# A two-layer graph kernel: one k|v|q table, its preparation spread over other queues, and a PSUM operand for the masks and weights of the first loop

### Which function is being tuned?

```python
# first layer (N = 6250, H = 8 heads of DH = 16)
q = (X @ Wq).reshape(N, H, DH); k = (X @ Wk).reshape(N, H, DH); v = (X @ Wv).reshape(N, H, DH)
scores = jnp.einsum('ehd,ehd->eh', q[dst], k[src]) / jnp.sqrt(jnp.float32(DH))
m = jax.ops.segment_max(scores, dst, num_segments=N)
ex = jnp.exp(scores - m[dst])
denom = jax.ops.segment_sum(ex, dst, num_segments=N)
alpha = ex / (denom[dst] + 1e-09)
agg = jax.ops.segment_sum(alpha[:, :, None] * v[src], dst, num_segments=N)
h1 = _layer_norm(X + agg.reshape(N, D) @ W0, ln1_g, ln1_b)
ff = jax.nn.relu(h1 @ fc1_w + fc1_b) @ fc2_w + fc2_b
x = _layernorm(x + _layer_norm(h1 + ff, ln2_g, ln2_b))
...
# second layer: two weight sets, one for each half of the edges
m = jnp.concatenate([x[src], edge_attr, req_e], axis=-1)
h = jax.nn.relu(m @ W1 + b1) @ W2 + b2
h_in, h_out = ...  # segment_sum(h, dst) of the two halves
x = _layernorm(x + jax.nn.relu(((1.0 + eps) * x + h_in + h_out) @ Wu + bu))
```

### Which lines change?

The two tables become one, with a row of k|v|q for each node; a group is stored by one DMA instead of two, and source numbers are multiplied by three so that a gather still takes k|v of a node. The message table holds both messages of a node side by side and is also stored by one DMA per group. The copies of the edge columns (before on SyncE's queue) and the loads of the weights (before on ScalarE's queue) are issued on GpSimd's queue, ahead of its gathers. The chunk tables are computed in later groups, and the second one is stored and read back by SyncE after the first chunks of the first loop. In the first loop, the column numbers that the masks are compared with, and the weights of the weighted products, lie in PSUM (bank 4); ScalarE writes the exponentials twice, to PSUM and to the tile it wrote before.

```diff
-        kv_tab = dram("kv_tab", (N, 2 * D), F32)
-        q_tab = dram("q_tab", (NW, D), F32)
+        kvq_tab = dram("kvq_tab", (NW, QKV), F32)
...
+        columns, weights = bank(4)[:, 2 * P:3 * P], bank(4)[:, 3 * P:3 * P + HW]
...
             def store_rows(i):
-                sp.dma_start(by_row(kv_tab, i * GRP, GRP), kvst_s[0:NT, u, :, D:QKV]).then_inc(s_kvo[u], 16)
-                sp.dma_start(by_row(q_tab, i * GRP, GRP), kvst_s[0:NT, u, :, 0:D]).then_inc(s_kvo[u], 16)
+                sp.dma_start(by_row(kvq_tab, i * GRP, GRP)[:, :, 0:QKV], kvst_s[0:NT, u, :, :]).then_inc(s_kvo[u], 16)
...
-                if i == 2:
-                    store_table(0)
-                    sp.wait_ge(s_ea, 16 * 10)
-                    sp.dma_start(firsts[1].rearrange("(b c) -> b c", c=1), marks(d1), allow_slow_non_contiguous=True).then_inc(s_first[1], 16)
-                if i == 3:
-                    load_table(0)
-                    sp.wait_ge(s_first[1], 16)
-                    spread(1)
                 if i == 7:
-                    store_table(1)
-                if i == 8:
-                    load_table(1)
+                    first_loads()
...
             load_queries(2, 0)
+            sp.wait_ge(s_tab, 2)
+            sp.dma_start(tabs[1], tbe[0:TE, 0:5].bitcast(I32)).then_inc(s_tabo[1], 16)
...
+            sp.wait_ge(s_tabo[1], 48)
+            sp.dma_start(tab_sb[1][:, :], tabs[1].rearrange("(a e) f -> a (e f)", a=1)).then_inc(s_tabi[1], 16)
...
             with sp.Fori(0, GROUPS) as i:
                 sp.wait_ge(n_ys, i + 2)
-                for h in range(2):
-                    sp.dma_start(y_tab[h * N:(h + 1) * N, :].rearrange("(p t) d -> p t d", t=TILES)[:, ds(i * GRP, GRP), :],
-                                 v3(yst[:, ds((i % 2) * (GRP * 2 * D), GRP * 2 * D)], GRP)[0:NT, :, h * D:(h + 1) * D]).then_inc(n_yo, 16)
+                sp.dma_start(y_tab.rearrange("(p t w) d -> p t (w d)", t=TILES, w=2)[:, ds(i * GRP, GRP), :],
+                             v3(yst[:, ds((i % 2) * (GRP * 2 * D), GRP * 2 * D)], GRP)[0:NT, :, :]).then_inc(n_yo, 16)
...
...
         @block.gpsimd
+            pool.dma_start(one(d0[0:1]), fill[0:1, 0:1]).then_inc(s_d0, 16)
...
+            pool.wait_ge(s_pre, 1)
+            pool.dma_start(d0[1:1 + E].rearrange("(h p c) -> p h c", h=2, c=EQ), v3(dstf, 2)[0:EP]).then_inc(s_d0, 16)
...
+            pool.dma_start(firsts[0].rearrange("(b c) -> b c", c=1), marks(d0[1:1 + NB * CH]), allow_slow_non_contiguous=True).then_inc(s_first[0], 16)
+            pool.dma_start(w0_sb[:, :], w0).then_inc(s_w2, 16)
...
+            pool.wait_ge(s_first[0], 16)
+            spread(0)
...
+            pool.wait_ge(s_tab, 1)
+            pool.dma_start(tabs[0], tbe[0:TE, 0:5].bitcast(I32)).then_inc(s_tabo[0], 16)
...
+            pool.dma_start(tab_sb[0][:, :], tabs[0].rearrange("(a e) f -> a (e f)", a=1)).then_inc(s_tabi[0], 16)
...
-                        g.indirect_dma_start(kv_s[:, r, t, :], None, kv_tab,
+                        g.indirect_dma_start(kv_s[:, r, t, :], None, kvq_tab.rearrange("n (a d) -> (n a) d", a=3),
...
         @block.scalar
                 if b_ is not None:
+                    if a_ is not None:
+                        act.wait_ge(l_lr, minus1)
                     act.wait_ge(l_d, minus2)
+                    a.activation(weights.rearrange("p (g h) -> p g h", g=G), dif.rearrange("p (h g) -> p g h", h=H), ACT.Exp)
                     a.activation(contrib_s[:, u, :, :, DH], dif.rearrange("p (h g) -> p g h", h=H), ACT.Exp)
...
         @block.vector
+            ts(v3(srcb, 2)[0:EP, 0, :], v3(srci, 2)[0:EP, 0, :], 2.0, None, ALU.mult)
+            ts(v3(srcb, 2)[0:EP, 1, :], v3(srci, 2)[0:EP, 1, :], 2.0, 1.0, ALU.mult, ALU.add).then_inc(s_pre, 1)
...
+            ts(srci[0:EP], srci[0:EP], 3.0, None, ALU.mult).then_inc(s_pre, 1)
...
-                if i == 1:
+                if i == 4:
                     chunk_table(0)
-                if i == 6:
+                if i == 8:
                     dve.wait_ge(s_tabo[0], 32)
                     chunk_table(1)
...
+            v.tensor_copy(columns, iota_row[:, :])
...
             def masks(u):
-                tt(hot_s[:, u, :, :], iota_row[:, None, :].to_broadcast([P, G, P]), dcr_s[:, u, :, None].to_broadcast([P, G, P]),
+                tt(hot_s[:, u, :, :], columns[:, None, :].to_broadcast([P, G, P]), dcr_s[:, u, :, None].to_broadcast([P, G, P]),
                    ALU.is_equal).then_inc(l_hot, 1)
...
             def weighted(u, r):
-                dve.wait_ge(l_e, minus2)
                 for s0, s1, done in ((0, PVA, l_pva), (PVA, G, l_pvb)):
                     tt(contrib_s[:, u, s0:s1, :, 0:DH], kv_s[:, r, s0:s1, D:2 * D].rearrange("p g (h w) -> p g h w", h=H),
-                       contrib_s[:, u, s0:s1, :, DH:AW].to_broadcast([P, s1 - s0, H, DH]), ALU.mult).then_inc(done, 1)
+                       weights.rearrange("p (g h) -> p g h", g=G)[:, s0:s1, :, None].to_broadcast([P, s1 - s0, H, DH]), ALU.mult).then_inc(done, 1)
...
+                if b_ is not None:
+                    dve.wait_ge(l_e, minus2)
                 if a_ is not None:
                     across((r + 3) % RING)
```

More of the change, by code:

```diff
@@ L189, in gnn_kernel @@
         srci = carve(2 * EQ).bitcast(I32)
-        srcb = carve(EQ).bitcast(I32)
+        srcb = carve(2 * EQ).bitcast(I32)
         dsti = carve(2 * EQ).bitcast(I32)
@@ L286, in gnn_kernel @@
         v3 = lambda a, b: a.rearrange("p (b c) -> p b c", b=b)
+        one = lambda a: a.rearrange("(a n) -> a n", a=1)
         acts = lambda j: j // 2 + 1
@@ L336, in _ @@
         def _(sp):
-            for k, w in enumerate((wq, wk, wv)):
+            for k, w in enumerate((wk, wv, wq)):
                 sp.dma_start(wqkv[:, k * D:(k + 1) * D], w).then_inc(s_w, 16)
@@ L345, in _ @@
                     sp.dma_start(v3(xs[:, :], TILES)[NT:P, :, :], x_rows[0:P - NT, :, :]).then_inc(s_xr, 16)
[L347 to L389, removed]
             by_row = lambda t, a, n: t[0:N, :].rearrange("(p t) d -> p t d", t=TILES)[:, a:a + n, :]
@@ L397, in store_rows @@
                 sp.wait_ge(s_cv, vecs(i * GRP + GRP - 1))
-                sp.dma_start(by_row(kv_tab, i * GRP, GRP), kvst_s[0:NT, u, :, D:QKV]).then_inc(s_kvo[u], 16)
-                sp.dma_start(by_row(q_tab, i * GRP, GRP), kvst_s[0:NT, u, :, 0:D]).then_inc(s_kvo[u], 16)
-            for i in range(GROUPS):
-                store_rows(i)
-                if i == 2:
-                    store_table(0)
-                    sp.wait_ge(s_ea, 16 * 10)
-                    sp.dma_start(firsts[1].rearrange("(b c) -> b c", c=1), marks(d1), allow_slow_non_contiguous=True).then_inc(s_first[1], 16)
-                if i == 3:
-                    load_table(0)
-                    sp.wait_ge(s_first[1], 16)
-                    spread(1)
-                if i == 7:
-                    store_table(1)
-                if i == 8:
-                    load_table(1)
[L416 to L429, removed]
+                sp.dma_start(by_row(kvq_tab, i * GRP, GRP)[:, :, 0:QKV], kvst_s[0:NT, u, :, :]).then_inc(s_kvo[u], 16)
             entry0 = lambda chunk, f, top_: sp.value_load(tab_sb[0][0:1, ds(5 * chunk + f, 1)], min_val=0, max_val=top_)
@@ L447, in load_queries, with first_loads @@
                 base = entry0(chunk, 1, N)
-                sp.dma_start(v3(qwin, 2)[:, u, :], q_tab[ds(base, W), :]).then_inc(l_qw[u], 16)
+                sp.dma_start(v3(qwin, 2)[:, u, :], kvq_tab[ds(base, W), 2 * D:QKV]).then_inc(l_qw[u], 16)
+            def first_loads():
+                sp.wait_ge(s_tabi[0], 32)
+                sp.wait_ge(s_arr, 16 * 3)
+                sp.wait_ge(s_d0, 48)
+                for c in range(RING):
+                    load_index(c, c)
+                for c in range(2):
+                    load_heads(c, c)
+                load_line(0)
+            for i in range(GROUPS):
+                store_rows(i)
+                if i == 7:
+                    first_loads()
+            n0 = sp.value_load(iters_sb[0:1, 0:1], min_val=1, max_val=ITERS0)
+            bases(sp, (l_dcr, 0), (l_hT, 0))
+            ended = counter(sp, "ended", BASE + 1)
+            picked = counter(sp, "picked", BASE - 1)
+            formed = counter(sp, "formed", BASE + 3)
+            asked = counter(sp, "asked", BASE + 2 * NP_)
+            all_i = counter(sp, "all_i", 16)
+            all_d = counter(sp, "all_d", 32)
+            all_e = counter(sp, "all_e", 16)
+            all_f = counter(sp, "all_f", 0)
+            all_l = counter(sp, "all_l", 48)
             def sp_edges(r, new, a_, b_, c_, e_):
@@ L474, in sp_edges @@
                         sp.reg_add(c, c, 32)
[L476 to L480, removed]
             for k in range(3):
-                sp.wait_ge(s_kvo[k], 32 * len(range(k, GROUPS, KVR)))
+                sp.wait_ge(s_kvo[k], 16 * len(range(k, GROUPS, KVR)))
+            sp.sem_inc(s_init, 1)
             for c in range(2):
```

(124 more changed lines are left out.)

### What did one profiled run look like?

One profiled execution on the slowest core, in us unless ns is written; L12 is line 12 of the kernel. 1 busy time (PEld: TensorE's weight loads), 2 busy tenths in 40 slices (PEclk: granted clock), 3 DMA queues, 4 the chain that ended last, 5 costly groups with the idle time before them and its releaser, 6 DMA issues.

```text
span 2658.3 us, 31902 instructions
## 1 busy us (share of the span) xinstructions
PE 1520.8 (57%) x7344; PEld 1161.0 (44%) x7345; DVE 1439.3 (54%) x2989; ACT 737.5 (28%) x1446; POOL 1743.0 (66%) x1609
## 2 busy tenths in 40 slices
PE   2514555555555555555556774666666666666665
PEld 1214444544444444544445553444444444444443
DVE  2206666666666666666665553355545555455554
ACT  1123333333333333333324542111111111111111
POOL 1027788777777788777743111777777777777774
PEclk9856666666666666666668987777777787777777
DMA  3347444444444444444420111222222222222221
GB/s 121 102 130 231 145 128 130 130 132 132 137 142 133 130 130 128 130 132 133 139 81 10 29 29 39 61 65 63 63 65 64 64 64 62 65 64 64 64 62 47
DMA packets 171864, 255.07 MB, mean 96 GB/s; under 512 B 74245, under 2 KB 125725, under 8 KB 171698
## 3 DMA queue, kind: packets, MB, share of 16 engines
q0 software_dynamic: 62720, 154.24, 21.4%
q1 hardware_dynamic: 104692, 98.28, 11.7%
q10 hardware_dynamic: 4418, 2.18, 0.3%
HBM read 233.05 MB, written 27.91 MB: 98 GB/s over the span
## 4 chain that ended last, share of the span: by engine, by line
POOL 54%; issue 19%; DMA 9%; DVE 5%; PE 4%; SPq 3%; ACT 3%; ACTq 2%; DVEq 0%; POOLq 0%
POOL arena L621 35%; POOL arena L666 20%; DMA arena<-y_tab,arena 5%; DMA q_tab<-arena 2%; DMA arena<-i 2%; ACT arena L830 1%; PE ps L1108 1%; DVE arena L1524 1%; SPq L528 1%; PE ps L1071 1%; DVE arena L1433 1%; PE ps L1047 1%; ACTq L696 1%; SPq L398 1%; DVE arena L1443 0%
## 5 line engine op out<-in xcount | busy, mean ns | idle before, releaser
L621 POOL DMA_INDIRECT arena<-kv_tab,arena x784 | 949.6, 1211 | 402.4 <-issue 402.4
L666 POOL DMA_INDIRECT arena<-y_tab,arena x784 | 739.8, 944 | 259.3 <-issue 238.7
L1007 PE MATMUL ps<-arena 128*128 128x128 f32 x1596 | 263.1, 322 | 391.7 <-DVE arena L1337 338.8
L1007 PEld LDWEIGHTS ps<-arena 128*128 128x128 f32 x1596 | 234.0, 227 | 416.7 <-issue 416.6
L1047 PE MATMUL ps<-arena 128*128 128x136 f32 x1568 | 320.9, 392 | 154.9 <-DVE arena L1392 154.9
L1047 PEld LDWEIGHTS ps<-arena 128*128 128x128 f32 x1568 | 311.2, 296 | 181.6 <-issue 181.6
L897 ACT ACTIVATE arena<-arena 128x512 f32<-128x512 f32 x224 | 123.3, 572 | 796.0 <-DVE arena L1524 795.9
L1156 PEld LDWEIGHTS ps<-arena 128*128 128x128 f32 x1568 | 265.8, 244 | 164.7 <-ACT arena L897 88.5
L1337 DVE TENSOR_TENSOR arena<-ps,arena 128x512 f32<-128x512 f32 x224 | 138.6, 619 | 365.9 <-DMA arena<-kv_tab,arena 365.9
L1524 DVE TENSOR_TENSOR arena<-ps,arena 128x512 f32<-128x512 f32 x224 | 134.7, 621 | 356.2 <-DMA arena<-y_tab,arena 347.4
L1156 PE MATMUL ps<-arena 128*128 128x128 f32 x1568 | 287.1, 337 | 31.1 <-ACT arena L897 30.6
(11 more groups left out here) (206 smaller groups left out, 2005.7 us busy)
## 6 DMA issues: line engine op xcount, KB each, us to landing
arena<-d SPq DMA_DIRECT2D x59, 897.0 KB, 5.5
arena<-kv_tab,arena POOLq DMA_INDIRECT x784, 4.6
arena<-y_tab,arena POOLq DMA_INDIRECT x784, 2.5
eat<-ea SPq DMA_DIRECT2D x59, 112.0 KB, 2.0
kv_tab<-arena SPq DMA_DIRECT2D x10, 625.0 KB
ea<-in_edge_attr_dram SPq DMA_DIRECT2D x2, 3125.0 KB, 19.2
y_tab<-arena SPq DMA_DIRECT2D x20, 312.5 KB
arena<-q_tab SPq DMA_DIRECT2D x59, 64.0 KB, 4.9
```

Of the source, the lines that this page charges most:

```text
L621: g.indirect_dma_start(kv_s[:, r, t, :], None, kv_tab, bass.IndirectOffsetOnAxis(ap=v3(idx, RING)[:, r, t:t + 1], axis=0)).then_inc(l_g[r] ...
L666: g.indirect_dma_start(yg_s[:, r, t, :], None, y_tab, bass.IndirectOffsetOnAxis(ap=v3(idx1, 2)[:, u, t:t + 1], axis=0)).then_inc(m_g[r][k] ...
L1007: last = mm(bank(k)[:, t * D:(t + 1) * D], hotT_s[:, u, s0 + t, :], v3(qwin, 2)[:, u, :])
```

### How fast was the old version?

| What | Value |
|---|---|
| Median of three executions | 2662.53 us (2659.41 to 2662.58) |
| The profiled execution: its own time, and its span | 2660.55 us, 2658.3 us |
| Busy: TensorE, VectorE, ScalarE, GpSimd | 57%, 54%, 28%, 66% of the span |
| First copy of the preparation on ScalarE starts (chain of waits) | 46.96 us |
| One store of a group's q on the chain of waits | up to 17.56 us |
| First loop, stretch 600 to 900 us: GpSimd, VectorE, TensorE, ScalarE busy | 240.01, 194.74, 162.36, 101.40 us |
| Chain that ended last, by engine | GpSimd 54%, issue 19%, DMA 9%, VectorE 5%, TensorE 4% |

### What happened to the run time?

Run time went down by 8.3%.

The changed kernel takes 2440.23 us (median of eight executions, 2434.63 to 2442.63) against 2660.81 us (2658.01 to 2662.62) for the kernel before, run beside it: a ratio of 0.9168, with a 95% interval of 0.9158 to 0.9178. The forecast was 2410 us, with 2365 to 2465 us as its range. The profiled execution took 2442.48 us, with a span of 2440.6 us.

A forecast was written before the change was run, and what follows sets the result against it. The prediction took GpSimd to set the pace where the change acts. From 2662.5 us it took 205 (first-loop gathers), 43 (preparation) and 5 (message store), giving 2409, say 2410 us, with 2365 to 2465 us likely.

The forecast's parts named there:

- the forecast's reading: First loop: GpSimd is held off while VectorE works from SBUF alone, one long gather per chunk of 14.
- Its rival: First loop: products' SBUF writes or ScalarE's work cause the long gather, which stays; with 59 slow issues, 2775 us; no chance given.
- The rest of the loop could follow: First loop: other engines can keep up with 14 x 1.25 = 17.5 us per chunk; early long gathers stood 14.8 us apart.
- the loop's term: First loop: gathers fall from 949.6 us to 784 x 0.95 = 745 us, so 205 us go.
- the sum: Whole kernel: 2662.5 - 205 - 43 - 5 = 2409 us, stated as 2410 us.
- SyncE falling behind: First loop: named with VectorE as an uncertainty at the higher pace; no size given.
- The start of the gathers: Preparation: first gather moves from 173.83 to near 130 us, 43 us less, with about 59 GpSimd DMAs at 1.25 us.
- The middle: Message table: its single store saves about 5 us.
- The three terms: Savings of 205 us in the first loop, 43 us in the preparation and 5 us from the message table's single store.

### Why was the prediction right, and which terms were mis-sized?

**The main cause.** The gain is GpSimd's: in the first loop VectorE held off one gather per chunk while it formed the mask and the weighted products from SBUF operands, and no longer does once one operand is in PSUM. With these operands alone put into the kernel before, the whole took 2465.0 us against 2656.4 us, and the mean gather fell from 1211 to 954 ns. With the SBUF operands put back into the changed kernel, it took 2631.4 us, with a mean of 1206 ns. With the mask's SBUF operand alone put back, it took 2530.8 us, and the held gather lasted 3.02 us instead of 4.83 us: it ended 0.84 us behind the mask's end, as the longer one ended 0.83 us behind the products'. So the forecast's reading, that the gather is held for as long as the SBUF-only work goes on, was right. Its rival, that the products' writing to SBUF or ScalarE's passes hold the gather, was wrong.

The Trainium skill's page "SBUF — State Buffer", section "Who interferes with whom", says that a VectorE instruction with two SBUF inputs contends with a GpSimd instruction that reads SBUF, and that one with at most one SBUF input, outside its two-port modes, does not. This case agrees: 4.72 us for a gather beside the one, 0.95 us beside the other. That a gather counts as an SBUF reader because its row numbers lie there is an inference that no run here tests.

**The rest of the loop could follow.** The forecast took long gathers 14.8 us apart early in the loop as a sign that the other engines can do a chunk in less than 17.5 us. That held: 784 gathers took 1000.1 us from the first to the end of the last, 17.6 us per 14 once the one wait of 13 us is taken out ((1000.1 - 13.0) / 56).

**The size of the loop's term.** Forecast: 205 us less. Measured: 188.0 us, so this term was 17 us too large. The gathers themselves lost 200.7 us, since a mean of 955 ns is slightly more than the 0.95 us that the sum used. The other 12.7 us are a new wait of 12.97 us before the fifth chunk, which the sum did not hold. The forecast named SyncE falling behind only as a risk of the higher pace, and the pace is not the reason: with the SBUF operands put back a wait of 11.55 us was there too. Two copies of the edge attributes in DRAM, issued at 172.4 us, filled the DMA engines (share 1.00), and a chunk's load of destinations beside them took 26.3 us instead of about 5. With the copies after the loop the kernel took 2425.3 us, a ratio to the kernel before of 0.9132 instead of 0.9168, and the wait was gone. In the kernel before with the PSUM operands alone, the same copies at 195.7 us slowed a load to 22.65 us, but GpSimd waited only 1.67 us. There they came sooner after the first gather and with no chunk table ahead of them on SyncE's queue, so their place seems to count as well as their size; which part of the place does was not tested.

**The start of the gathers.** Forecast: from 173.8 to about 130 us, reckoned from GpSimd's own queue of 59 DMAs at 1.25 us each. Measured: 138.45 us. The size came close by luck, for the reasoning was wrong: GpSimd was through its preparation at 90.9 us, with most issues at about 0.55 us, and then waited 47.5 us for the table's stores on SyncE's queue. These set the preparation. With two short-run stores per group instead of one the first gather came at 154.6 us, and with the weights loaded from ScalarE's queue again at 151.6 us: the one store and the early start give about 16 and 13 of the 35.4 us, each uncertain by some us, since the same preparation put the first gather at 134.8 to 138.5 us in four traces.

**The middle.** Forecast: 5 us less from the single store of messages. Measured: 5.8 us more between the loops, so the sum had this stage's sign wrong. The store did save something: from the start of the last copy on GpSimd to the first gather of messages the time fell by 2.3 us (from 21.95 to 19.64 us). Against this, the end of the loop behind its last gather took 3.9 us longer. That is no new cost: the work behind the last gather was done 37 us after that gather's start in both kernels, so the time by which that one gather became shorter was not won. And between the first and the last work of GpSimd's node passes there was 4.2 us more: more of the rounds lasted 24 us, with a granted clock of 0.81 to 0.86, and fewer 22 us, with one of 0.92 to 0.98. That the clock is the reason in these rounds is read from the windows and was not tested.

The three terms missed by 17, 8 and 11 us, all the same way, which is the difference between 2409 and the measured 2440 us to within 5 us.

### What carries over to other kernels?

Where GpSimd's gathers set the pace, look in the timeline for a gather that is several times as long as its neighbours, and at what VectorE does just then: if that has two SBUF inputs, move one of them to PSUM. Here the mask took the same time either way (2006 ns before, 2005 ns after), and ScalarE's second writing of the weights did not set the pace. A large background copy belongs where no small loads are waited for: a wait of 13 us at the start of the loop went when the copy was issued after it, and the ratios put the gain at some 10 us. Before a stage is sized by the queue that a change makes longer, ask which transfer ends last in it.

### What did the runs show of the hardware?

- A gather held off by VectorE is held for the whole of the instructions with two SBUF inputs, back to back, and ended 0.83 to 0.84 us behind them: 4.83 us for mask and both products, 3.02 us for the mask alone. The passage from the mask to the first product did not let it through.
- In the preparation a store of the table ran at 130 GB/s of all traffic with a DMA share of 0.31 while nothing else was running (120 to 130 us). With two stores per group in shorter runs all traffic was slower at much the same share (114 GB/s at 0.34 from 100 to 111 us, against 136 GB/s at 0.35 with one store), and the first gather came 16.1 us later. The Trainium skill's page "DMA: Bandwidth & Descriptors", section "Why a DMA increments its semaphore by 16 and not by 1", says that a DMA is spread over the largest number of engines up to 16 that divides the slowest dimension of both sides. By that rule an estimate for the 125 rows of a store is 5 of 16 engines, or 0.31, and the trace agrees with the figure; no run here changed the number of rows.
